# First stage of a four-layer graph network: VectorE's constant operands in a PSUM bank, and two product banks for three

### What does this kernel compute?

```python
edge_index = jnp.stack([src, dst])
h = relu(layernorm(x))
x = x + segment_sum(edge_weight[:, None] * h[src], dst) @ W + b      # L0: sums by src as row, gathers dst
...
x = x + (1 + eps) * h + segment_sum(relu(h[src] + edge_attr), dst)   # L1
...
x = x + A(A(h))                                                      # L2: A = normalised adjacency with self loops
...
x = x + segment_sum(h[row] * norm[:, None], col)                     # L3: the same norm, by column
```

### What was edited?

Once, before the first slot, VectorE copies the number row `ioc` (256 bf16) and the masks `msk` to PSUM bank 2, bit for bit as float32. The first stage's one-hots (`soh`, `doh`, `oha`) and the masked counts (`hsm`) then read these copies. Bank 2 no longer takes products of counts: these go in turn through banks 6 and 7, and TensorE waits for the eviction before the last one instead of the one before that.

```diff
+        ioS = B8[2][:, :].bitcast(BF16)[:, 0:256]
+        mskS = B8[2][:, :].bitcast(BF16)[:, 256:256 + 6 * SB].rearrange("p (s t two) -> p s t two", s=3, two=2)
...
         def product_bank(c, e):
-            return B8[(2, 6, 7)[(c * 5 + e) % 3]]
+            return B8[(6, 7)[(c * 5 + e) % 2]]
...
+            ch.put(v.tensor_copy(B8[2][:, 0:128], ioc[:, :].bitcast(F32)))
+            ch.put(v.tensor_copy(B8[2][:, 128:128 + 3 * SB], msk[:, :, :, :].rearrange("p s t two -> p (s t two)").bitcast(F32)))
...
             def make_oha(K, s):
-                                ioc[:, 0:NB].rearrange("p (c two) -> p c two", two=2).unsqueeze(1)
+                                ioS[:, 0:NB].rearrange("p (c two) -> p c two", two=2).unsqueeze(1)
...
             def make_hsm(K, s):
-                                msk[0:CT, s, :, :].unsqueeze(2).to_broadcast([CT, SB, NB // 2, 2]),
+                                mskS[0:CT, s, :, :].unsqueeze(2).to_broadcast([CT, SB, NB // 2, 2]),
...
             def columns(K, g, last=False):
-                one_hots(soh[:, o, :, :], smd[:, r, :, 0, :], GB, 128, ioc)
+                one_hots(soh[:, o, :, :], smd[:, r, :, 0, :], GB, 128, ioS)
...
             def windows(K, g, last=False):
-                one_hots(doh[:, o, :, :], smd[:, r, :, 1, :], GB, 256, ioc)
+                one_hots(doh[:, o, :, :], smd[:, r, :, 1, :], GB, 256, ioS)
...
             def bucket(K, g):       # TensorE
-                    reached(t, e_cv, c * 5 + (e - 2))
+                    reached(t, e_cv, c * 5 + (e - 1))
                     bank = product_bank(c, e)
```

### What did one profiled run look like?

The page is one execution under the profiler, slowest core; times in us unless marked ns, Lnnn a source line. Parts: engine busy times, 40 slices in busy tenths (PEclk is TensorE's granted clock), DMA queues, the critical chain, the costliest instruction groups (busy, mean ns, idle before and its releaser), DMA issues.

```text
span 8670.3 us, 239228 instructions
## 1 busy us (share of the span) xinstructions
PE 6342.1 (73%) x98024; PEld 5410.4 (62%) x98025; DVE 5145.1 (59%) x7428; ACT 3592.5 (41%) x6626; POOL 4920.3 (57%) x4228
## 2 busy tenths in 40 slices
PE   5666656656655666666656665699999899999999
PEld 4444444444444444444444444588888899999999
DVE  5655555656655555555555565899999610112665
ACT  3544444444544444444444444588888400000000
POOL 2677777777777777777777776688888300000000
PEclk5766767776766677667766677799999999999999
DMA  6766666666666666666666666599999988888998
GB/s 169 213 199 200 198 194 191 205 197 199 203 198 191 189 190 201 198 190 207 196 188 199 188 206 190 183 318 318 316 315 317 292 267 263 282 279 282 277 266 212
DMA packets 1540125, 1968.87 MB, mean 227 GB/s; under 512 B 620045, under 2 KB 1204095, under 8 KB 1538767
## 3 DMA queue, kind: packets, MB, share of 16 engines
q1 hardware_dynamic: 1064800, 1272.38, 49.3%
q10 hardware_dynamic: 374342, 523.47, 19.2%
q0 software_dynamic: 100000, 158.60, 5.8%
HBM read 1335.36 MB, written 618.65 MB: 225 GB/s over the span
## 4 chain that ended last, share of the span: by engine, by line
PE 43%; issue 18%; DVE 17%; another core or an unknown queue 11%; ACT 6%; DMA 1%; POOL 1%; ACTq 1%; SPq 1%; DVEq 0%; POOLq 0%
PE pG L2350 9%; PE pG L2377 7%; PE pT L2233 5%; DVE doh L1727 5%; ACT stg L2588 3%; PE pT L2350 3%; PE pG L2189 2%; PE pG L2233 2%; PE pR L2350 2%; DVE msum L1939 2%; DVE val L1735 2%; PE pG L2200 2%; PE pT L2237 2%; DVE rm L1780 2%
## 5 line engine op out<-in xcount | busy, mean ns | idle before, releaser
L1425 POOL DMA_INDIRECT recB<-rec,qpos x3125 | 3823.7, 1224 | 1631.3 <-issue 835.3
L2233 PE MATMUL pT<-soh,doh 128*128 128x128 bf16 x7064 | 1192.5, 266 | 515.7 <-issue 309.9
L2588 ACT CAST stg<-pT 128x512 fp8e4<-128x512 f32 x1766 | 1000.3, 589 | 1200.7 <-remote 583.3
L2233 PEld LDWEIGHTS pT<-soh,doh 128*128 128x128 bf16 x7064 | 688.8, 117 | 688.3 <-issue 386.5
L1735 DVE TENSOR_REDUCE val<-pG 128x5 f32<-128x490 f32 x628 | 416.0, 662 | 1011.5 <-remote 461.1
L1727 DVE TENSOR_TENSOR doh<-dm,pG 128x2560 bf16<-128x2560 bf16 x530 | 795.1, 1500 | 1.2 <-ACT dm L2674 1.1
L1727 DVE TENSOR_TENSOR doh<-smd,ioc 128x2560 bf16<-128x2560 bf16 x530 | 792.3, 1495 | 0.0
L2314 PE MATMUL pG<-mpl,doh 128*128 128x144 bf16 x10388 | 763.5, 226 | 33.4 <-POOL mpl L1476 24.8
L2233 PE MATMUL pG<-soh,doh 128*128 128x128 bf16 x3536 | 598.9, 266 | 250.5 <-issue 166.3
L2588 ACT CAST stg<-pG 128x512 fp8e4<-128x512 f32 x884 | 521.4, 590 | 599.4 <-remote 292.3
L2314 PEld LDWEIGHTS pG<-mpl,doh 128*128 128x128 bf16 x10388 | 665.8, 96 | 62.5 <-POOL mpl L1476 50.0
(11 more groups left out here) (268 smaller groups left out, 15861.6 us busy)
## 6 DMA issues: line engine op xcount, KB each, us to landing
recB<-zt ACTq DMA_DIRECT2D x102, 2425.5 KB
brec<-recB SPq DMA_DIRECT2D x477, 495.0 KB
erec<-recB SPq DMA_DIRECT2D x477, 495.0 KB, 5.4
cl<-cA SPq DMA_DIRECT2D x80, 2560.0 KB, 10.9
cA<-stg ACTq DMA_DIRECT2D x530, 320.0 KB
cl<-cA SPq DMA_DIRECT2D x40, 2720.0 KB, 11.3
drow<-dlD SPq DMA_DIRECT2D x157, 640.0 KB
srowB<-srD SPq DMA_DIRECT2D x265, 320.0 KB, 5.7
```

Source lines behind the costliest of these rows:

```text
L1425: p.indirect_dma_start(recF, bass.IndirectOffsetOnAxis(ap=qpos[:, s, c:c + 1], axis=0), rec[:, s, c, :], None).then_inc(s_sc[s], 16)
L2233: ins = t.matmul(bank[:, h * 256 + b * 128:h * 256 + b * 128 + 128], doh[:, o, 2 * e + b, h * 128:(h + 1) * 128], soh[:, o, 2 * e + b, :], ...
L2588: a.copy(stg[:, o, :, e * 256:(e + 1) * 256], product_bank(c, e)[:, :].rearrange("p (h x) -> p h x", h=2), saturate=False).then_inc(e_cv, 1)
```

### How fast was the old version?

| | before |
|---|---|
| median of 3 runs | 8489.18 us (8478.76 to 8489.93) |
| span of the profiled execution | 8670.3 us |
| busy shares of the span: PE, PEld, DVE, ACT, POOL | 73%, 62%, 59%, 41%, 57% |
| 600 to 5600 us, in the first stage: granted clock of PE | 0.70 to 0.71 of full |
| the same stretch: DMA busy share | 0.64 to 0.66 |
| GpSimd's share of the chain of waits | 1% |

### Did it help?

New time over old: 0.8728, so faster.

| | before | after |
|---|---|---|
| median | 8489.56 us (4 runs) | 7411.66 us (4 runs, 7401.40 to 7418.10) |
| ratio | | 0.8728 (0.8716 to 0.8741) |
| span of the profiled execution | 8670.3 us; a second one 8530.9 us | 7412.0 us |
| mean of a scatter on GpSimd | 1224 ns; second profile 1350 ns | 989 ns |

The kernel became 1078 us faster, 12.7%.

A forecast was written before the change was run, and what follows sets the result against it. The prediction saw no engine full in the first stage, GpSimd nearest. Of some 550 us less hold-up, about 150 us would reach the end, less 50 us of new TensorE waits: net 100 us, 8390 us (8180 to 8530, 8 cases in 10).

The forecast's parts named there:

- both operands in SBUF hold GpSimd up: First stage: VectorE operations reading both operands from SBUF seem to delay GpSimd's scatters, 0.96 us alone, 1.23 us on average.
- a quarter of the relief reaches the end: First stage: of some 550 us of hold-up removed, about 150 us shortens the kernel; GpSimd mostly waits longer for TensorE instead.
- GpSimd's 1% of the chain of waits: Ground for passing on only a quarter: GpSimd holds only 1% of the chain of waits.
- The size of the hold-up: First stage: GpSimd's scatters lose 2863 x 0.27, about 760 us; some 550 us goes, as remainders still read SBUF twice.
- two product banks cost 50 us: TensorE's products of counts: the lost bank lets TensorE run ahead less, putting 50 us of new waits on the path.
- reading the numbers from PSUM costs VectorE nothing: First-stage one-hots and slot operations: speed should stay, as the second stage's one-hot from PSUM takes 1475 ns against 1496 ns.

The follow-up runs named there:

- two banks alone: The kernel before with two product banks (6 and 7) for three, VectorE still reading numbers and masks from SBUF: 8459.00 us for 8498.64 us, ratio 0.9955.
- no pacing: The kernel before without the waits that pace GpSimd's scatters on TensorE's products and ranks, data waits kept: 8494.95 us for 8498.64 us, ratio 0.9998.

### Why was the prediction wrong: the mechanism held, its passage to the end did not?

**The main cause.** In the first stage GpSimd issued its scatters (the indirect DMAs that send records to HBM) without slack, and VectorE's operations with both operands in SBUF held them up for about 1225 us: 3125 scatters at 1350 ns on average, for 958 ns undisturbed (the median). With the numbers and masks in PSUM the mean is 989 ns, and 96 us of hold-up are left. The other 1129 us went from GpSimd's issue time, and the kernel became 1078 us faster (8489.56 to 7411.66 us). The forecast was 100 us.

| kernel | mean of a scatter, ns | hold-up over 958 ns, us | time, us |
|---|---|---|---|
| before, second profile | 1350 | 1225 | 8533 |
| two banks alone | 1332 | 1168 | 8459 |
| no pacing | 1329 | 1159 | 8495 |
| after, wide one-hot from SBUF | 1176 | 682 | 7996 |
| after | 989 | 96 | 7412 |

(Hold-up is the scatters' busy time less 3125 x 0.958 us. The times are from three sets of runs: the kernel before took 8490 us in that of after, 8499 us in that of the two banks and of no pacing, and 8526 us in that of the other two rows.)

**That both operands in SBUF hold GpSimd up** was right. With the number row of the wide one-hot alone back in SBUF the kernel took 7995.7 us for 7411.7 us (some 550 us more by the ratios to the kernel before in each set), and that one-hot took 1485 ns for 1474. The Trainium skill says in "SBUF — State Buffer", section "Who interferes with whom", that a VectorE instruction with two SBUF inputs contends with a GpSimd instruction that reads SBUF and not with one that only writes it. The trace agrees on both: a scatter, which takes its offsets from SBUF, lasted 5.83 us under five such operations, and a memset put ahead of each scatter, which only writes, took 205 to 256 ns in all 3125 cases and at most 231 ns in the 623 that lay beside `rm` or `rl`, which have two SBUF operands. The Trainium skill infers in the same section that a `tensor_tensor` leaves descriptor generation alone; these indirect scatters were held up all the same, and no run here tells whether at the reading of their offsets or at the descriptors.

**That a quarter of the relief reaches the end, about 150 us, because a faster GpSimd mostly waits longer at its pacing points** was the step that failed. Nearly all of it reached the end: 1129 us of hold-up went, and 1078 us of time. Taking 312 scatters away gave 395 us (393 us of their own time and gaps), and a memset ahead of each scatter, which made GpSimd's stage 305 us longer, cost 299 us. A faster GpSimd did not wait longer at its pacing points: after the change 315 waits for products took 104 us, 0.33 us each, about the gap of 0.30 us that lies between any two scatters; and taking the pacing waits away from the kernel before changed nothing (0.9998). The prediction read slack from an execution that took 181 us more than the median. There GpSimd waited 206 and 113 us for products and 165 us for a queue; in a second profile of the same kernel the waits for products were 30 us, 0.30 us each. The other ground, GpSimd's 1% of the chain of waits, was no better: 11% of that span in the chain is an unnamed queue, and part of it is likely the scatters. VectorE's operation that writes a slot's records waits until the scatters of those that it overwrites have landed; it waited 665.5 us for the unnamed queue in the first profile, and in the second 291.9 us for the scatters by name. A chunk's data are loaded back only when its scatters have landed, and ScalarE waited 1438.7 us for a chunk's loads in the second profile.

**The size of the hold-up**, 760 us with 550 us of it removable, was a second miss. It was read from the same execution, in which a scatter took 1224 ns on average and not 1350, and the operations that stayed were charged by their busy time. The two remainders are 30% of the busy time of VectorE's long operations with two SBUF operands, but left alone in the kernel after they hold the scatters up by no more than 96 us, where all together had made 1225, 8%. What cost most were such operations back to back, in which a scatter that had been caught was not let go: the 204 scatters that overlapped four or more of them lost 764 us of the 1225.

**That two product banks cost 50 us** was wrong in sign: alone they made the kernel 40 us faster (0.9955, 0.9940 to 0.9969). What makes that small gain wasn't settled.

**That reading the numbers from PSUM costs VectorE nothing** was right: 1474 ns for 1496.

### What carries over to other kernels?

Where GpSimd issues indirect DMAs, compare the mean of one with its median: here the difference, times their number, was what VectorE's operations with two SBUF operands took from it, and a constant operand moved to PSUM gave most of that back at no cost to VectorE. Before calling an engine's waits slack, take off the gap that it leaves between any two instructions, and compare the profiled span with the median of the times; when the two differ, a profile of another execution may show no such waits. The share of an engine in the chain of waits says little where its work ends in a queue that the trace can't name: look for who waits for the data that it sends.

### What did the runs show of the hardware?

- A scatter caught under five operations with two SBUF operands took 5.83 us, 4.87 us more than the median; beside a single `rm` of 0.64 us it took 1.43 us. The 50 scatters of the second profile of before that overlapped six such operations back to back lost 4.87 to 4.88 us each. The hold-up of such a sequence is not the sum of what its parts cost alone.
- The 1747 scatters of that profile that lay beside no VectorE operation of over 0.4 us with two SBUF operands took the median time, 0.958 us, on average.
- The gap between two scatters, 0.30 us, is not wholly lost: a memset of 221 ns put into it made the round longer by about 0.1 us (305 us in 3125 rounds).
- The 0.3 us gaps and 0.96 us scatters give an estimate of this kernel's floor: without any hold-up a slot of 20 scatters takes 20 x 1.26 = 25.2 us on GpSimd, and the kernel after stands near that, at 26.4 us (4126 us from the first of 3125 scatters to the last).
